# Expert tiles in pairs inside the attention stage: eight pairs in its prologue, five in each of its first 12 units

## The chip, the cores and the metric

One core of one Trainium2 chip. The metric is the device time of one execution of the whole program in microseconds. A core has five engines with a queue of instructions each: TensorE (PE; its weight loads are shown apart as PEld), VectorE (DVE), ScalarE (ACT), GpSimd (POOL) and SyncE (SP, which here issues DMAs).

## The reference, cut to what matters

```python
xn = layernorm(x)                         # x: 8 x 1024 x 256
# attention: 16 heads of 16, rotary q and k, relative position bias, causal
q, k, v = split_heads(xn @ Wq, xn @ Wk, xn @ Wv)
q, k = rope(q), rope(k)
attn = softmax(where(causal, q @ k.T / sqrt(16) + rel_emb[buckets], -1e9))
s = merge_heads(attn @ v) @ Wo
# experts: 8, two per token, weights w from a softmax over the router's logits
ffn = sum over e of w[:, e] * ((silu(xn @ Wg[e].T) * (xn @ Wu[e].T)) @ Wd[e].T)
out = x + s * silu(ffn)
```

## The kernel before, in words

Four stages run one after the other, each a function with its own program for every engine.

`phase_a` normalizes 8 blocks of 1024 tokens, works out the router's two experts per token, and scatters every token (POOL, L238) into a queue in device memory that is sorted by expert (`queue_x`); it also writes `xn` transposed (`xT`) and a table with the row and the expert of each of 136 expert tiles of 128 tokens (`tile_table`). Its SP also loads the weights of all eight experts.

`phase_b` (L467) runs the 136 expert tiles from resident weights, `b_ps` being its PSUM. One tile is: load of 128 rows (SP, L524), transposes, gate and up product (L589: two matmuls of 512 columns, four records in the trace), tanh on ACT (L644), two vector steps (L673, L678), transposes, down product (L607), copy, store to `tiles_y`. It is software-pipelined: between the parts of one tile PE does parts of its neighbours. Its SP loads the tables that attention needs (`att_wqkv`, cos, sin, the skewed bias rows) beside the tiles.

`phase_c` (L699) is attention in 32 units: 8 blocks times 4 groups of 4 heads. What a unit does is written out by hand as a plan that every engine follows. `OWN` holds the unit's own 50 steps, 39 pieces (scores of one key tile by one head or two: PE product at L1076, bias on DVE at L1213, exponential on ACT at L1274) and 11 products with the values (`pv`, L1087). Work for later units is put in at given steps, through a ring of three PSUM banks that PE takes strictly in turn: the row maxima of the next unit (`MAX_AT`; scores at L1057, maximum on DVE at L1183), the transposes of q and k of the unit after (`QKT_AT`), the projections of the unit three ahead (`PROJ_AT`). PE's instruction for a ring bank waits until the user three places before has let it go. SP moves small rows (`c_part` into `c_qst` and `c_kst`) and the maxima (`c_mpart`), POOL does the rotation (`rope`, L1333 to L1343), the splitting of q and k into bf16 terms, and the scaling of the result (`norm`). One gate per unit runs on POOL: gather the two expert rows of 256 tokens (L1362 to L1370), weight them (L1379), add (L1385), wait for ACT's tanh (L1281), two more steps (L1388, L1390). These lines set where the work sits:

```python
        QKT_AT = (10, 14)
        PROJ_AT = (18, 26, 39, 44)
        MT_AT = 47
        GATE_AT = 30
        START = -3
```

Units -3 to -1 are the prologue: they hold only the work for later units, none of their own. `phase_d` (L1479 on) multiplies by Wo, by the gates and adds x.

## Time and profile before

| | us |
|---|---|
| three runs, median | 2111.69 |
| three runs, from and to | 2111.18 to 2116.74 |
| profiled execution as timed | 2113.51 |
| its span in the trace | 2111.7 |
| PE busy | 1761.2 (83%) |
| DVE busy | 1513.8 (72%) |
| ACT busy | 1056.6 (50%) |
| POOL busy | 952.2 (45%) |

The page cuts the span into 40 slices of 52.8 us. PE and its clock read, in tenths:

```profile
PE   4352699999996898998898899899889889988767
PEclk8555799999997799999999999999999999999889
```

Read from the left: four slices of the first stage (4352, with the clock near half), the experts with seven 9s and the clock at 9, a dip to 6 at the change to attention, then a row of 8 and 9, and the output stage. A share of a whole span mixes these stages; what a change costs is read from the stretch that it touches.

### The profile page before, as it was taken

How to read it: one execution, taken by the hardware profiler on the slowest of the kernel's cores; microseconds unless marked ns; L12 is line 12 of the kernel's file. 1: busy time of each engine (PE TensorE's matmuls, PEld its weight loads, DVE VectorE, ACT ScalarE, POOL GpSimd, SP SyncE). 2: the span in 40 equal slices, each digit the busy share in tenths (PEclk: the TensorE clock that was granted, in tenths of full speed). 3: DMA queues.
4: the chain of work that ended last, by engine and by line, in shares of the span. 5: the costliest groups of instructions: out<-in, count | busy, mean ns of one | idle time of the engine just before them, and what ended most of it. 6: DMA issues, size and time to landing. Idle time of an engine off the chain costs nothing. (4 is left out here: it accounts for less than half of the span.)

```text
span 2111.7 us, 41982 instructions
## 1 busy us (share of the span) xinstructions
PE 1761.2 (83%) x10133; PEld 941.6 (45%) x10134; DVE 1513.8 (72%) x4710; ACT 1056.6 (50%) x2307; POOL 952.2 (45%) x1018
## 2 busy tenths in 40 slices
PE   4352699999996898998898899899889889988767
PEld 3351366666664343444444344444344444442255
DVE  5565233333436899898899889889899888989445
ACT  1010233333332366766676666576667667666522
POOL 2776211111115356556456556546545655553200
PEclk8555799999997799999999999999999999999889
DMA  5775333322223443443363353344345344433099
GB/s 180 253 275 195 130 112 105 107 91 86 88 82 53 55 83 69 72 83 65 62 100 55 69 96 57 68 88 70 62 82 81 52 89 73 64 64 59 26 321 326
DMA packets 178699, 219.04 MB, mean 104 GB/s; under 512 B 60567, under 2 KB 136602, under 8 KB 176460
## 3 DMA queue, kind: packets, MB, share of 16 engines
q1 hardware_dynamic: 159308, 164.84, 36.1%
q0 software_dynamic: 19200, 51.93, 7.0%
q8 instruction: 85, 1.39, 0.3%
q14 instruction: 106, 0.87, 0.2%
HBM read 95.70 MB, written 76.69 MB: 82 GB/s over the span
## 5 line engine op out<-in xcount | busy, mean ns | idle before, releaser
L1274 ACT ACTIVATE c_prob<-c_ps 128x512 f32<-128x512 f32 (+2 forms) x1248 | 646.2, 568 | 250.9 <-DVE c_ps L1213 226.3
L1076 PE MATMUL c_ps<-c_qst,c_kst 99*128 99x512 bf16 (+3 forms) x1536 | 437.7, 337 | 38.2 <-ACT c_prob L1274 25.1
L1213 DVE TENSOR_TENSOR c_ps<-c_ps,att_bias 128x240 f32<-128x240 f32 (+2 forms) x896 | 379.7, 437 | 109.9 <-PE c_ps L1076 100.9
L1057 PE MATMUL c_ps<-c_kst,c_qst 96*128 96x512 bf16 (+3 forms) x1536 | 419.6, 341 | 35.8 <-issue 18.8
L1183 DVE CUSTOM_DVE_ANT_1 c_ps<-c_ps,att_biasT 128x512 f32<-128x512 f32 x600 | 408.0, 707 | 17.0 <-PE c_ps L1057 14.3
L1087 PE MATMUL c_ps<-c_prob,c_vst 128*32 128x512 f32 (+3 forms) x3072 | 330.0, 502 | 44.4 <-ACT c_prob L1274 42.6
L1076 PEld LDWEIGHTS c_ps<-c_qst,c_kst 99*128 99x128 bf16 x1536 | 135.4, 98 | 393.9 <-ACT c_prob L1274 197.6
L589 PE MATMUL b_ps<-ffn_wgu,b_xT 128*128 x544 | 258.4, 598 | 0.8 <-ACT b_xT L637 0.4
L673 DVE SCALAR_TENSOR_TENSOR b_ga<-b_th,b_ps 128x256 f32<-128x256 f32 x136 | 57.2, 421 | 275.5 <-ACT b_th L644 275.5
L562 POOL DMA_DIRECT2D tiles_y<-b_y x136 | 73.5, 540 | 349.4 <-DVE b_y L686 349.0
L1057 PEld LDWEIGHTS c_ps<-c_kst,c_qst 96*128 96x128 bf16 x1536 | 140.0, 99 | 173.1 <-DVE c_mp L1183 51.8
L1188 DVE TENSOR_REDUCE c_mp<-c_ps 128x1 f32<-128x384 f32 (+3 forms) x352 | 216.8, 632 | 0.0
L1039 PE MATMUL c_ps<-att_wqkv,att_xT 128*128 128x192 f32 x1024 | 192.0, 333 | 5.5 <-PEq L470 5.4
L1039 PEld LDWEIGHTS c_ps<-att_wqkv,att_xT 128*128 128x128 f32 x1024 | 178.7, 195 | 18.8 <-issue 5.8
L1183 DVE CUSTOM_DVE_ANT_0 c_ps<-c_ps,att_biasT 128x256 f32<-128x256 f32 (+2 forms) x424 | 163.3, 428 | 23.0 <-PE c_ps L1057 21.2
L1350 POOL TENSOR_TENSOR c_rest<-c_rest,c_part 128x512 f32<-128x512 f32 x64 | 73.9, 1155 | 219.8 <-ACT c_rest L1257 219.8
L238 POOL DMA_INDIRECT queue_x<-a_xn,a_slot x128 | 124.8, 975 | 83.9 <-issue 38.5
L1370 POOL DMA_INDIRECT c_y<-tiles_y,c_row_now x128 | 123.4, 964 | 58.8 <-issue 32.8
L644 ACT ACTIVATE b_th<-b_ps 128x256 f32<-128x256 f32 x136 | 52.1, 383 | 189.0 <-PE b_ps L589 189.0
L1183 DVE DVE_READ_ACCUMULATOR2_ANT c_mp<- 128x1 f32 x1024 | 142.2, 139 | 0.0
L607 PE MATMUL b_ps<-ffn_wd,b_hT 128*128 x544 | 139.9, 380 | 0.5 <-ACT b_hT L651 0.5
L1087 PEld LDWEIGHTS c_ps<-c_prob,c_vst 128*32 128x32 f32 x3072 | 60.8, 108 | 150.9 <-ACT c_prob L1274 87.0
(142 smaller groups left out, 2223.5 us busy)
## 6 DMA issues: line engine op xcount, KB each, us to landing
c_qst<-c_part SPq DMA_DIRECT2D x192, 128.0 KB, 4.6
c_kst<-c_part SPq DMA_DIRECT2D x192, 128.0 KB, 5.8
b_xt<-queue_x SPq DMA_DIRECT2D x136, 128.0 KB, 2.1
tiles_y<-b_y POOLq DMA_DIRECT2D x136, 128.0 KB, 2.2
a_xb<-in_x SPq DMA_DIRECT2D x8, 1024.0 KB, 6.3
xT<-a_xT SPq DMA_DIRECT2D x8, 1024.0 KB, 12.0
att_xT<-xT SPq DMA_DIRECT2D x8, 1024.0 KB, 5.8
gate<-c_z SPq DMA_DIRECT2D x32, 256.0 KB
```

Of the source, the lines that this page charges most:

```text
L238: nc.gpsimd.indirect_dma_start(xs[:, :], bass.IndirectOffsetOnAxis(ap=slot[:, j, c * T + t:c * T + t + 1], axis=0), xn[:, j, t, :], None). ...
L589: ins = M.matmul(gu_ps[:, j % 2, :], xT[:, j % 2, k, :], wgu[:, bass.ds(e, 1), k, :].rearrange("p o n -> p (o n)"), start=(k == 0), stop=( ...
L607: ins = M.matmul(y_ps[:, j % 2, 0:D], hT[:, j % 2, k, :], wd[:, bass.ds(e, 1), k, :].rearrange("p o n -> p (o n)"), start=(k == 0), stop=( ...
L1039: ins = M.matmul(bank[:, t * 256:t * 256 + 3 * G * HD], xT[:, k, (2 * p + t) * P:(2 * p + t + 1) * P], wqkv[:, k, j % NG, :], start=(k == ...
L1057: ins = M.matmul(bank[:, c:c + keys], qst[0:KROWS, j % NG, h, qt * P:(qt + 1) * P], kst[0:KROWS, j % NG, h, k0:k0 + keys], start=True, sto ...
L1076: ins = M.matmul(st_ps[q % NS][:, at:at + e - c], kst[0:KROWS + MROWS, j, h, kt * P:(kt + 1) * P], qst[0:KROWS + MROWS, j, h, kt * P + c:k ...
L1087: ins = M.matmul(o_ps[32 * h:32 * h + 32, c0:c1], vst[:, g, kt, h, :], prob[:, (kt * G + h) % PS, c0 - kt * P:c1 - kt * P], start=(kt == 0 ...
L1183: ins = V.tensor_tensor_reduce(out=scores, in0=scores, in1=table, scale=1.0, scalar=LOWEST, op0=ALU.add, op1=ALU.max, accum_out=out[:, h, ...
L1188: ins = V.tensor_reduce(out[:, :, 1], bank, AX.X, ALU.max)
L1213: V.tensor_tensor(near, near, bias[:, j * G + h:j * G + h + per, 0:w], ALU.add).then_inc(biased, 1)
L1274: nc.scalar.activation(prob[:, at:at + per, c:e], st_ps[q % NS][:, 0:per * (e - c)].rearrange("p (h k) -> p h k", h=per), ACT.Exp).then_in ...
L1370: nc.gpsimd.indirect_dma_start(y[:, c, t, :], None, ys[:, :], bass.IndirectOffsetOnAxis(ap=row_now[:, c, t:t + 1], axis=0)).then_inc(y_loa ...
```

## The change

`phase_b` is gone. Its 136 tiles become 68 pairs inside `phase_c`, as further users of the ring: one bank for the transposes of both tiles, one for each gate and up product, one for the transposes of the results, one for both down products. `FIRST` puts pairs 0 and 1 into unit -3, 2 and 3 into unit -2 and 4 to 7 into unit -1. Each of units 0 to 11 gets five pairs, which start at steps 0, 8, 16, 24 and 32 and end 13 steps later (`FFN_BASE`, `FFN_AT`). Weights are no longer resident: SP loads those of a pair's two experts for every pair (2 x 512 KB and 2 x 256 KB), into one buffer for each, and reads the expert and row numbers from the table before. `c_shared` is one buffer for the rows, the tanh and the result of a pair, and in later units for the gate.

Since the gates need all experts, units 0 to 15 have none, and units 16 to 31 have two each, at steps 30 and 43. Attention's tables are loaded in `phase_a`, the expert weights no longer are. The tables for the rotation shrink to one head and POOL reads them by broadcast; two more buffers are shared to make room.

```diff
+            for dst, name in ((att["wqkv"], "wqkv"), (att["cos"], "cos"), (att["sin"], "sin")):
+                sp.dma_start(dst[:], cst[name]).then_inc(att["loaded"], 16)
             sp.wait_ge(f_ready, 1)
...
-            def for_later(blk):
-
-                sp.dma_start(ffn["wgu"][:, bass.ds(blk, 1)], cst["wgu"][:, bass.ds(blk, 1)]).then_inc(ffn["loaded"], 16)
-                sp.dma_start(ffn["wd"][:, bass.ds(blk, 1)], cst["wd"][:, bass.ds(blk, 1)]).then_inc(ffn["loaded"], 16)
...
+            skewed = (frow_dram.rearrange("n p r -> n (p r)")[:, P - 1:P - 1 + P * (NREL - 1)]
+                      .rearrange("n (p r) -> n p r", p=P))
             for j in range(2):
                 sp.wait_ge(xT_stored[j], 16 * (B // 2))
+            sp.dma_start(att["xT"][:], xT_dram[0]).then_inc(att["loaded"], 16)
+            sp.wait_ge(f_stored, 16 + 16 * B)
+            for h in range(H):
+                sp.dma_start(att["biasT"][:, h + 1, :], skewed[2 * h + 1, :, 0:2 * P]).then_inc(att["tables"][h // G], 16)
+                sp.dma_start(att["bias"][:, h, :], skewed[2 * h, :, 0:WB]).then_inc(att["tables"][h // G], 16)
+            for j in range(2):
                 sp.wait_ge(slot_stored[j], 32 * (B // 2))
-            sp.wait_ge(f_stored, 16 + 16 * B)
...
-def phase_b(nc, cst, ffn, att, frow_dram, xT_dram, xs, ys, tab):
...
-        GATE_AT = 30
-
+        STACK_AT = (17, 21, 26)
+        CTX_AT = 9
+        GATE_AT = (30, 43)
...
+        MU = 5
+        NM = NX // 2
+        NF = 3 * NG
+        NGATE = 4 * NG
+        FIRST = {-3: (0, 1), -2: (2, 3), -1: (4, 5, 6, 7)}
+        FFN_BASE = (0, 8, 16, 24, 32)
+        FFN_AT = (("load", 0), ("x", 3), ("load_d", 3), ("gu0", 5), ("gu1", 7), ("h", 9), ("y", 11), ("store", 13))
+        FFN_RING = ("x", "gu0", "gu1", "h", "y")
...
+        def mac(u, k):
+
+            if isinstance(u, int) and u < 0:
+                return FIRST[u][k]
+            return u * MU + (MF + k)
...
+            whole = ("load", "x", "load_d", "gu0", "gu1", "h", "y", "store")
+            if u == -3:
+                return (ffn(0, "load") + ring(PROJ) + ffn(0, *whole[1:]) + ffn(1, *whole))
+            if u == -2:
+                return (ffn(0, "load") + ring(QKT) + [("stack", 0)] + ffn(0, "x", "load_d")
+                        + [("p1", 0), ("p1", 1), ("stack", 1)] + ffn(0, "gu0", "gu1") + [("stack", 2)]
+                        + ring(PROJ) + ffn(0, "h", "y", "store") + ffn(1, *whole))
+            return (ffn(0, *whole) + ffn(1, *whole) + ffn(2, "load")
+                    + ring(QKT) + [("stack", 0)] + ffn(2, "x", "load_d")
+                    + [("p1", 0), ("p1", 1), ("stack", 1)] + ffn(2, "gu0", "gu1") + [("stack", 2)]
+                    + ffn(2, "h", "y", "store") + ffn(3, *whole) + ring(MAXI[:12]) + ring(PROJ) + ring(MAXI[12:])
+                    + [("ring", ("mT",)), ("m",)])
...
+            if u >= 1:
+                todo.append((CTX_AT, ("ctx",)))
+            if u < NF:
+                for k, base in enumerate(FFN_BASE):
+                    todo += [(base + at, ffn_step(k, name)) for name, at in FFN_AT]
+                todo += [(at, ("ring", ("skip",))) for at in (30, 37)]
+            elif u >= NGATE:
+                todo += [(GATE_AT[0], ("gate", 0)), (GATE_AT[1], ("gate_store", 0)), (GATE_AT[1], ("gate", 1))]
...
+            if u < NU - 1:
+                out.append(("m",))
+            if u >= NGATE:
+                out.append(("gate_store", 1))
+            return out
...
+        LOOPS = ((1, NF // NG), (NF // NG, NGATE // NG), (NGATE // NG, B - 1))
...
+            def experts(m):
+                return [nc.sync.value_load(tab[0:1, 1, bass.ds(m * 2 + a, 1)], min_val=0, max_val=E - 1)
+                        for a in range(2)]
+
+            def ffn_load(m):
+
+                rows = [nc.sync.value_load(tab[0:1, 0, bass.ds(m * 2 + a, 1)], min_val=0, max_val=NROW - P)
+                        for a in range(2)]
+                which = experts(m)
...
+                for a in range(2):
+                    sp.dma_start(fx[:, a, :], xs[bass.ds(rows[a], P), :]).then_inc(fx_loaded, 16)
+                for a in range(2):
+                    if later(m, 1):
+                        sp.wait_ge(fh_ready, m * 2 - 1 + a)
+                    sp.dma_start(wgu[:, a], cst["wgu"][:, bass.ds(which[a], 1)].rearrange("p o k n -> p (o k) n")
+                                 ).then_inc(wgu_loaded[a], 16)
+
+            def ffn_load_d(m):
+                which = experts(m)
+                if later(m, 1):
+                    sp.wait_ge(fy_ready, m)
+                for a in range(2):
+                    sp.dma_start(wd[:, a], cst["wd"][:, bass.ds(which[a], 1)].rearrange("p o k n -> p (o k) n")
+                                 ).then_inc(wd_loaded[a], 16)
+
+            def ffn_store(m):
+                sp.wait_ge(fy_ready, m + 1)
+                sp.dma_start(ys[bass.ds(m * 2 * P, 2 * P), :].rearrange("(t p) d -> p t d", p=P), fy[:]
+                             ).then_inc(fy_stored, 16)
...
+                    m = mac(w, it[1])
+                    if it[2] == "x":
+                        pe.wait_ge(fT_ready, m * 2 + 1)
+                    elif it[2] == "h":
+                        pe.wait_ge(fT_ready, m * 2 + 2)
+                    elif it[2] == "y":
+                        pe.wait_ge(fy_ready, m + 1)
+                    else:
+                        pe.wait_ge(fh_ready, m * 2 + (1 if it[2] == "gu0" else 2))
+                elif it[0] != "skip":
+                    pe.wait_ge(max_done, (w + 1) * NMAX + (MAXI.index(it) + 1))
...
+                    a = 0 if name == "gu0" else 1
+                    pe.wait_ge(fT_ready, m * 2 + 1)
+                    pe.wait_ge(wgu_loaded[a], m * 16 + 16)
+                    for k in range(KD):
+                        ins = M.matmul(bank, fT[:, a, k, :], wgu[:, a, k, :], start=(k == 0), stop=(k == KD - 1))
+                ins.then_inc(ring_full, 1)
...
+            def swiglu(m, a, bank):
+
+                v.wait_ge(fth_ready, m * 2 + a + 1)
+                V.scalar_tensor_tensor(out=fth[:, a, :], in0=fth[:, a, :], scalar=1.0, in1=bank[:, 0:F],
+                                       op0=ALU.add, op1=ALU.mult).then_inc(fga_ready, 1)
+                v.wait_ge(fga_ready, m * 2 + a + 1)
+                V.tensor_tensor(fh[:, a, :], bank[:, F:2 * F], fth[:, a, :], ALU.mult).then_inc(fh_ready, 1)
...
+            def copy_y(m, bank):
+                if later(m, 1):
+                    v.wait_ge(fy_stored, m * 16)
+                V.tensor_copy(fy[:].rearrange("p t d -> p (t d)"), bank).then_inc(fy_ready, 1)
...
             def body(u):
-                gather(u)
                 if later(u, 1):
-                    norm(u - 1, u == 1 if isinstance(u, int) else False)
+                    norm(u - 1)
+                split(u + 2)
+                rope(u + 3)
+
+            def body_gate(u):
+                g = u * 2 - 2 * NGATE
+                gather(g)
+                norm(u - 1)
                 if not (isinstance(u, int) and u + 2 >= NU):
                     split(u + 2)
-                gate(u, 0)
-                gate(u, 1)
+                gate(g, 0)
+                gate(g, 1)
+                gather(g + 1)
                 if not (isinstance(u, int) and u + 3 >= NU):
-                    rope(u + 3)
+                    rope(u + 3, (0,))
+                gate(g + 1, 0)
+                gate(g + 1, 1)
+                if not (isinstance(u, int) and u + 3 >= NU):
+                    rope(u + 3, (1,))
...
-            with pool.Fori(2, NU - 3) as u:
+            with pool.Fori(2, NGATE) as u:
                 body(u)
+            pool.wait_ge(yrow_ready, 4)
+            pool.wait_ge(fy_stored, 16 * NM)
+            with pool.Fori(NGATE, NU - 3) as u:
+                body_gate(u)
...
-            phase_c(nc, att, xT_dram, ctx_dram, slots_dram, dl_dram, unused, ys, gate_dram)
+            att["tables"] = [to_c.enter_context(nc.semaphore(f"att_tables{n}")) for n in range(NG)]
+            phase_a(nc, x, cst, att, xs, xT_dram, slots_dram, dl_dram, fvec_dram, frow_dram, tab, unused)
+            phase_c(nc, cst, att, xT_dram, ctx_dram, slots_dram, dl_dram, unused, tab, xs, ys, gate_dram)
             phase_d(nc, x, cst, att["ident"], ctx_dram, gate_dram, out)
 
```

**SP in the prologue.** Before, this is what SP issues right after the two tables at attention's start:

```order
L983 DMA c_slot<-slots 128x8x16
L984 DMA c_dl<-logit_diff 128x8x8
L969 DMA c_qst<-c_part 16x4x1024 [waits c_p0_ready]
L969 DMA c_qst<-c_part 16x4x1024 x2
L969 DMA c_kst<-c_part 16x4x1024 x3
L969 DMA c_qst<-c_part 16x4x1024 [waits c_p1_ready]
```

With the change, this stands in SP's queue at each pair of the prologue:

```order
L874 DMA tiles_y<-c_fy 128x2x256 [waits c_fy_ready]
L851 TENSOR_LOAD tile_table
...
L857 ISA [waits c_fT_ready]
L857 DMA c_shared<-queue_x 128x256
...
L861 ISA [waits c_fh_ready]
L861 DMA c_wgu<-in_wgu 128x1024
L861 ISA [waits c_fh_ready]
L861 DMA c_wgu<-in_wgu 128x1024
...
L869 DMA c_wd<-in_wd 128x512
...
L869 DMA c_wd<-in_wd 128x512
L874 DMA tiles_y<-c_fy 128x2x256 [waits c_fy_ready]
```

The store of one pair (`tiles_y`, L874), which waits for the copied result `c_fy`, stands ahead of every load of the next one; before, SP had only attention's own rows there.

**PE at the start of a unit** (L1076, then L1006, is a piece's score product; L1057, then L987, one for a maximum). Before:

```order
L1076 MATMUL c_ps<-c_qst,c_kst 128x512 [waits c_m_loaded,c_vones,c_kones]
L1076 MATMUL c_ps<-c_qst,c_kst 128x512
L1057 MATMUL c_ps<-c_kst,c_qst 128x384 [waits c_max_done]
L1076 MATMUL c_ps<-c_qst,c_kst 128x512
L1057 MATMUL c_ps<-c_kst,c_qst 128x384 [waits c_max_done]
L1057 MATMUL c_ps<-c_kst,c_qst 128x512 [waits c_max_done]
L1076 MATMUL c_ps<-c_qst,c_kst 128x512 [waits c_exped] x2
L1057 MATMUL c_ps<-c_kst,c_qst 128x512 [waits c_max_done]
L1076 MATMUL c_ps<-c_qst,c_kst 128x512 [waits c_exped] x2
L1057 MATMUL c_ps<-c_kst,c_qst 128x512 [waits c_max_done]
L1076 MATMUL c_ps<-c_qst,c_kst 128x512 [waits c_exped] x2
L1057 MATMUL c_ps<-c_kst,c_qst 128x512 [waits c_max_done]
```

With the change, in units 0 to 11, from the same place:

```order
L987 MATMUL c_ps<-c_kst,c_qst 128x384 [waits c_max_done]
L1006 MATMUL c_ps<-c_qst,c_kst 128x512
L987 MATMUL c_ps<-c_kst,c_qst 128x384 [waits c_max_done]
L987 MATMUL c_ps<-c_kst,c_qst 128x512 [waits c_max_done]
L940 MATMUL c_ps<-att_ident,c_shared 128x128 [waits c_fx_loaded,c_max_done]
...
L1006 MATMUL c_ps<-c_qst,c_kst 128x512 [waits c_exped] x2
L987 MATMUL c_ps<-c_kst,c_qst 128x512 [waits c_max_done]
L960 MATMUL c_ps<-c_wgu,c_fT 128x512 [waits c_wgu_loaded0,c_fT_ready,c_max_done]
...
L1006 MATMUL c_ps<-c_qst,c_kst 128x512 [waits c_exped] x2
...
L960 MATMUL c_ps<-c_wgu,c_fT 128x512 [waits c_wgu_loaded1,c_fT_ready,c_max_done]
...
L1006 MATMUL c_ps<-c_qst,c_kst 128x512 [waits c_exped] x2
...
L946 MATMUL c_ps<-att_ident,c_shared 128x128 [waits c_fh_ready,c_max_done]
```

Between pieces and maxima now stand the pair's transposes (L940), its two gate and up products (L960), each behind its weights, and the transposes of the result (L946).

**POOL in a unit with gates** (L1379 to L1390, then L1360 to L1370, is the gate; L1336 to L1343, then L1313 to L1325, is half a rotation). Before:

```order
L1379 TENSOR_TENSOR c_y<-c_y,c_w_now 128x1024 [waits c_y_loaded]
...
L1385 TENSOR_TENSOR c_z<-c_y 128x512 [waits c_g_stored]
...
L1388 TENSOR_TENSOR c_y<-c_y,c_z 128x512 [waits c_th_ready]
L1390 TENSOR_TENSOR c_z<-c_z,c_y 128x512 [waits c_z_step]
...
L1336 TENSOR_TENSOR c_ra<-c_qkf,att_cos 128x512 [waits c_qk_ready]
L1340 TENSOR_TENSOR c_rb<-c_qkf,att_sin 128x8x32 x2
...
L1343 TENSOR_TENSOR c_qkf<-c_ra,c_rb 128x512 [waits c_rope_step]
...
L1336 TENSOR_TENSOR c_ra<-c_qkf,att_cos 128x512 [waits c_qk_ready]
```

With the change, in units 16 to 31:

```order
L1360 TENSOR_TENSOR c_shared<-c_shared,c_w_now 128x1024 [waits c_y_loaded]
...
L1365 TENSOR_TENSOR c_shared<-c_shared 128x512 [waits c_g_stored]
L1368 TENSOR_TENSOR c_shared<-c_shared 128x512 [waits c_th_ready]
L1370 TENSOR_TENSOR c_shared<-c_shared 128x512 [waits c_z_step]
...
L1343 COPY c_row_now<-c_yrow 128x4
...
L1351 DMA c_shared<-tiles_y,c_row_now 128x256 [waits c_now_ready]
...
L1313 TENSOR_TENSOR c_ra<-c_qkf,att_cos 128x512 [waits c_qk_ready]
...
L1325 TENSOR_TENSOR c_qkf<-c_ra,c_rb 128x512 [waits c_rope_step]
...
L1360 TENSOR_TENSOR c_shared<-c_shared,c_w_now 128x1024 [waits c_y_loaded]
...
L1365 TENSOR_TENSOR c_shared<-c_shared 128x512 [waits c_g_stored]
L1368 TENSOR_TENSOR c_shared<-c_shared 128x512 [waits c_th_ready]
...
L1313 TENSOR_TENSOR c_ra<-c_qkf,att_cos 128x512 [waits c_qk_ready]
```

A second gather and half of the rotation now stand between the two gates, and the other half of the rotation comes after the second gate.

## Rows read from the trace of the kernel before

**Rows 1.** Stretches: us, busy PE, PEld, DVE, ACT, POOL (count), clock, DMA, GB/s.
```profile
122.00:144.00 22.00, 10.75 (x50) 10.14 (x50) 13.41 (x62) 2.44 (x5) 15.52 (x16) 0.50 0.72 261
260.00:600.00 340.00, 340.00 (x1348) 209.49 (x1347) 132.13 (x337) 114.30 (x337) 60.77 (x113) 1.00 0.30 97
683.00:718.00 35.00, 28.67 (x89) 11.91 (x87) 27.12 (x97) 5.08 (x14) 16.48 (x18) 0.60 0.42 61
1000.00:2000.00 1000.00, 885.88 (x5826) 404.94 (x5823) 871.43 (x2718) 666.10 (x1362) 545.69 (x539) 0.97 0.40 70
```

**Rows 2.** One line: count, ns min/median/max, first and last start us.
```profile
L589 PE MATMUL b_ps<-ffn_wgu,b_xT x544: 592/592/1217, 229.5 to 641.7; 128*128 x182
...
L1221 DVE RECIPROCAL c_rs<-c_ps x32: 341/350/358, 760.1 to 2005.6; 128x32 f32<-128x32 f32 x32
```

**Rows 3.** Order of time, seams: start us, us, engine, line, operation [idle before].
```profile
651.51 0.40 SPq L983 DMA_DIRECT2D c_slot<-slots  x1
...
719.59 1.01 PE L1076 MATMUL c_ps<-c_qst,c_kst 99*128 99x512 bf16 x2 [0.99 <-DMA c_qst<-c_mpart]
...
2011.26 0.50 SPq L1479
```

**Rows 4.** Order of time, SP's loads as the experts start; then the DMA view.
```profile
225.39 3.70 SPq L524 DMA_DIRECT2D b_xt<-queue_x  x4
...
229.13 0.43 SPq L545 DMA_DIRECT2D att_wqkv<-in_wqkv  x1
...
att_wqkv<-in_wqkv SPq DMA_DIRECT2D x1, 768.0 KB, 4.6
```

**Rows 5.** Order of time, the first two expert tiles.
```profile
229.53 3.78 PE L589 MATMUL b_ps<-ffn_wgu,b_xT 128*128 x4 [0.28 <-issue]
...
233.35 0.38 ACT L644 ACTIVATE b_th<-b_ps 128x256 f32<-128x256 f32 x1 [2.39 <-PE b_ps L589]
...
233.40 1.88 PE L589 MATMUL b_ps<-ffn_wgu,b_xT 128*128 x4
...
233.76 0.42 DVE L673 SCALAR_TENSOR_TENSOR b_ga<-b_th,b_ps 128x256 f32<-128x256 f32 x1 [32.74 <-ACT b_th L644]
234.22 0.42 DVE L678 TENSOR_TENSOR b_h<-b_ps,b_ga 128x256 f32<-128x256 f32 x1
```

**Rows 6.** Order of time, VectorE and the maxima at attention's start.
```profile
655.19 13.71 DVE L1132 MEMSET c_kst<- 3x16384 bf16 x1 [3.47 <-issue]
...
682.37 0.30 DVE L1161 COPY c_yw<-c_w 128x64 f32<-128x64 f32 x2
...
682.69 0.58 PE L1057 MATMUL c_ps<-c_kst,c_qst 96*128 96x128 bf16 x4 [1.74 <-DMA c_kst<-c_part]
```

**Rows 7.** Order of time, POOL, ACT and PE about two gates.
```profile
1223.41 1.90 POOL L1379 TENSOR_TENSOR c_y<-c_y,c_w_now 128x1024 f32<-128x1024 f32 x1
1225.47 1.27 POOL L1385 TENSOR_TENSOR c_z<-c_y 128x512 f32<-128x512 f32 x1 [0.16 <-POOL c_y L1379]
...
1228.33 0.62 ACT L1281 ACTIVATE c_y<-c_z 128x512 f32<-128x512 f32 x1
...
1229.02 1.26 POOL L1388 TENSOR_TENSOR c_y<-c_y,c_z 128x512 f32<-128x512 f32 x1 [2.28 <-ACT c_y L1281]
1230.37 1.28 POOL L1390 TENSOR_TENSOR c_z<-c_z,c_y 128x512 f32<-128x512 f32 x1
1231.61 1.27 POOL L1336 TENSOR_TENSOR c_ra<-c_qkf,att_cos 128x512 f32<-128x512 f32 x1
...
1234.33 1.28 POOL L1343 TENSOR_TENSOR c_qkf<-c_ra,c_rb 128x512 f32<-128x512 f32 x1
...
1236.55 0.87 ACT L1274 ACTIVATE c_prob<-c_ps 128x384 f32<-128x384 f32 x2 [0.47 <-DVE c_ps L1213]
...
1242.23 0.18 POOL L1362 CAST c_row_now<-c_yrow 128x4 uint32 x1
...
1247.18 0.95 POOL L1370 DMA_INDIRECT c_y<-tiles_y,c_row_now  x1 [0.30 <-issue]
```

More of the change, by code:

```diff
@@ L152, in phase_a @@
         dummy_done = sem("dummy_done")
+        far_zero = sem("far_zero")
         CST = 16 * 7
@@ L911, in ring_of @@
-        def ring_of(u):
-            return [st[1] for st in plan_of(u) if st[0] == "ring"]
-        NI = len(ring_of(1))
-        assert NI % NR == 0 and all(len(ring_of(u)) == NI for u in (-1, 0, 1))
-        NFILL = sum(len(ring_of(u)) for u in range(START, -1))
-        def ring_no(u, r):
-            if isinstance(u, int) and u < -1:
-                return sum(len(ring_of(w)) for w in range(START, u)) + r
-            short = NI - len(ring_of(NU - 3)) if isinstance(u, int) and u == NU - 2 else 0
-            return u * NI + (NI + NFILL - short + r)
@@ new lines, in before @@
+        def before(rep, r):
+            n = first_no[rep] + r - NR
+            return (ring_seq[n][0] - rep, ring_seq[n][1]) if n >= 0 else None
+        LOOPS = ((1, NF // NG), (NF // NG, NGATE // NG), (NGATE // NG, B - 1))
+        for lo, hi in LOOPS:
+            for u in range(lo * NG, hi * NG):
+                rep = lo * NG + u % NG
+                assert plans[u] == plans[rep]
+                assert (first_no[u] - first_no[rep]) % NR == 0
+                assert all(before(u, r) == before(rep, r) for r in range(NR))
```

587 lines of the change are left out of this document (239 added, 348 removed).

## The prediction

> **What bounds the kernel now.** I read the page's slices first, then a table by stretches, then one expert tile, one attention unit and the two seams in order of time. The stretches [rows 1] show two regimes with the same busiest engine. In the expert stage PE is busy 340.00 us of 340; nothing else is near (VectorE 132, ScalarE 114). In attention PE is busy 885.88 us of 1000 and VectorE 871.43. So the expert stage has no idle PE to give away, and attention has at most 11.4% of it.
>
> The units of work: an expert tile takes (641.7 - 229.5) / 135 = 3.05 us of PE [rows 2], so a pair takes 6.1. An attention unit takes (2005.6 - 760.1) / 31 = 40.2 us [rows 2], of which PE is busy 0.886 x 40.2 = 35.6. The seams [rows 3, 4]: the expert stage issues its first load at 225.4, attention its first at 651.5, the first probability piece of unit 0 runs at 719.6, the output stage starts at 2011.3. So the sum for before is 225.4 + 426.1 (experts) + 68.1 (attention's prologue) + 1291.7 (32 units and the end) + 100.4 (output) = 2111.7, the span. The profiled execution took 2113.51 us as timed, the median of three runs is 2111.69; I make the sum against the span, and the median lies on it.
>
> **The change part by part.**
>
> *Experts as a stage of their own.* Gone: -426 us, from 225.4 to 651.5, weights' wait and seam included.
>
> *Eight pairs in the prologue.* This is where I expect the first loss. The order shows that SP stores pair m and only then issues the loads of pair m+1, and the store waits for that pair's copied result; PE, too, has nothing between two pairs. So pairs 1 to 7 are strictly one after the other, loads included. One pair, from the copied result of the last: four table reads and four loads on SP. Before, one read and one load take 3.70 / 4 = 0.93 us [rows 4], a plain load issue 0.43; a read is then about 0.5, and four reads, two row loads and the first weight load take some 4.1 us. The weights land after about 4.1 more: a 768 KB load landed in 4.6 [rows 4], these are 512 KB with two loads ahead of them. That is 8.2. Then PE's own time of the pair without its first transposes, 5.7 of the 6.1 with the clock at 2.4 GHz, twice that at 1.2: the stage's first gate/up took 3.78, the next 1.88 [rows 5]. In between tanh and two vector steps, 0.38 + 0.42 + 0.42 with hand-overs 1.6, and two copies of 512 columns, some 0.8 each by tanh's 0.38 for 256 [rows 5]. Sum 8.2 + 5.7 + 1.6 + 1.6 = 17.1 warm, 22.8 cold. PE works some 6 us in each such round. In the blocks of the first stage, where it is busy 10.75 us of 22 in bursts, the granted clock is 0.50; in the prologue's stretch of maxima, busy 28.67 of 35, it is 0.60 [rows 1]. The cold end is the nearer: I take 20, and 7 x 20 = 140 (range 120 to 160).
>
> The clock is one place where a page speaks against the change. The Trainium skill ("TensorE: Matmul & The Clock Gate", section "HAM oscillation — how this bites in real kernels") describes a loop whose matmuls per round are shorter than the wait for the next weights: the clock falls in every wait and each round starts cold. The first stage's 0.50 agrees [rows 1]; by that rule alone all seven pairs would take the cold 22.8 and the sum would be 20 us longer.
>
> Pair 0 waits for something else. VectorE begins attention with a fill of 13.71 us and the decoding of the tables, done at 682.4 + 0.3, 31 us after the start [rows 6]; before, that lay beside the prologue's first loads. Now the two vector steps of pair 0 stand behind it. I allow 28 us (the decoding stood beside a busy POOL before) and 6 for the rest of the pair: 34. The projections of a unit stand between gate/up and the transposes of pair 2, and two more transposes ahead of pairs 2 and 6: 6 us. The maxima of unit 0 up to the first piece take 719.6 - 682.7 = 37 as before [rows 3, 6]. Prologue: 34 + 140 + 6 + 37 = 217 against 68.1: **+149** (range 125 to 175).
>
> *Five pairs in each of units 0 to 11.* PE gets 10 x 3.05 = 30.5 us per unit. Floor: PE never idles, 35.6 + 30.5 = 66.1. Added as they stand: 40.2 + 30.5 = 70.7. Above that come waits inside a pair: between gate/up of its second tile and the transposes of its result stand only two pieces and one maximum, three matmuls of 0.2 to 0.4 us, while tanh and two vector steps take some 1.6 [rows 5], in queues that also hold biases and maxima. I take 0.5 us of wait per pair, 2.5 per unit: 73. VectorE gets 10 x (0.42 + 0.42) and five copies, some 12 us on its 35, far below 73; the gate work that leaves these units was on POOL, busy 546 of 1000 [rows 1], and gives nothing back. So 12 x (73 - 40.2) = **+394** (range 12 x 66.1 to 12 x 80: 311 to 478). Weight traffic: 1.5 MB per pair, again for every pair. Each half of the gate/up weights has one buffer, free when the vector steps of the last pair are done and wanted some 8 us later; a 768 KB load landed in 4.6 us [rows 4]. I cost it at nothing, covered by those 8 us; if the cover is gone, see the rivals.
>
> *Two gates in each of units 16 to 31.* The second loss. ScalarE now has two tanh per unit, the second behind three pieces of key tile 5. Before, tanh ran at 1228.33 and the third of those exponentials started at 1236.55 [rows 7], so ScalarE comes to the second tanh at about 1237.0. POOL must do four things in between [rows 7]: the second half of the first gate, from 1229.02 to 1231.65; a new gather, 1242.23 to 1248.13 = 5.9; half a rotation, 1231.61 to 1235.61 = 4.0; the first half of the second gate, 1223.41 to 1226.74 = 3.3. It is done at 1231.65 + 13.2 = 1244.9. ScalarE's queue is in order: behind the waiting tanh stands the last exponential of key tile 5, and PE's product of that tile waits for it, with the row of maxima for the next unit queued behind it. So the unit is longer by 1244.9 - 1237.0 + 0.6 for tanh itself = 8.5, less about 1.2 that VectorE catches up: 7.3. POOL is then free some 3 us into the next unit, and its next due work comes later. Units 29 to 31 have no rotation in the way: 3.3. Sum 13 x 7.3 + 3 x 3.3 = 105; the rotation now reads its tables by broadcast, a form whose length no row shows, so 3 us per unit either way. I take **+105** (range 55 to 150). Units 12 to 15 have neither and stay at 40.2.
>
> *Moved into the first stage.* The bias tables are loaded at its end, 32 issues, while POOL still scatters; the stage ends with POOL, which puts the experts' weights out of the way of its scatters: between -8 and +4, I take -4. Output stage unchanged.
>
> Sum: 2111.7 - 426 + 149 + 394 + 105 - 4 = 2329.7, **2330 us**, 10% slower.
>
> **The rivals.**
>
> *A. The second tanh doesn't wait,* because POOL's new forms are faster or PE works ahead: the +105 falls, 2225. For it: POOL idles almost half of a unit now. Against: the four steps stand in one row and add up to 15.8 us where 8.7 are free.
>
> *B. Weights arrive late.* In attention the DMA engines are already 0.40 busy at 70 GB/s [rows 1]; five pairs add about 10 MB per unit, and SP's stacks of small rows stand between the weight loads. At 2.4 us per pair a unit takes 85: +144, 2474. Against: the expert stage moved 97 GB/s at a share of 0.30 [rows 1].
>
> *C. Faster: pairs fill what is idle, everywhere.* One mechanism: queues run far enough ahead that only PE's own time counts. A prologue pair costs 6.1 (8 x 6.1 = 49 in place of 149), a unit 66.1 (+311), the second gate nothing: 2111.7 - 426 + 49 + 311 - 4 = 2042. It decides once all waits together are under 70 us. Against: SP's order in the prologue forbids it, and one fT, one fx and one fh buffer hold one pair.
>
> The Trainium skill ("Perfetto Trace Analysis", section "Optimization Strategy") says that interleaving regimes can pay where the most contended engine changes from one to the other; by that rule the time would be nearer 2042. Here the rows name PE in both [rows 1], which leaves 11% of the attention units to win.
>
> *D. The units reach their floor and the rest is as forecast:* 2330 - 12 x 6.9 = 2247.
>
> **How the numbers follow.** Forecast 0.65, A 0.13, B 0.09, D 0.07, C 0.06. The forecast's own bounds are about +-80 (units +-60, prologue +-25, gates +-45, which are independent): 2250 to 2410. A and D lie within 2200; half of B's reach and all of C stay out, so 2200 to 2440. A difference of 0.3% is about what a measurement of this kernel can tell from no change. Faster by more than that: C alone, 0.06; within 0.3%: 0.02, where C falls short; slower 0.92.
>
> **What would show it.** Right: SP idle at the store of each prologue pair with PE idle 8 us or more per pair and the clock near half; 17 to 23 us from pair to pair; units 0 to 11 at 68 to 79 with PE above 0.9; in units 16 to 31 ScalarE idle some 7 us before its second tanh, released by POOL, and PE idle behind it. Wrong: gate/up of the prologue starting without waiting for weights; PE in units 0 to 11 waiting for weight loads by more than 1 us per pair (B); no idle time before the second tanh (A); units at 66 (D).

## The result and the profile after

The changed kernel takes 2481.64 us (median of four runs, 2473.96 to 2488.71) against 2111.43: a ratio of 1.1748, 95% interval 1.1707 to 1.1788. The forecast was 2330 with a range of 2200 to 2440, so the time is slower, as forecast, but by 370 us in place of 218, and outside the range.

The page of the changed kernel, its span and the two lines of slices for PE and its clock (40 slices, here of 62 us):

```profile
span 2479.8 us, 39347 instructions
...
PE   4432556988888889888888889977788778877757
...
PEclk6555776999999999999999999988888778888879
```

No row of 9s stands out any more: after the prologue (2556, the clock at 5 to 7) PE is at 8, in two slices at 9, for the units with pairs, at 9 for the four plain units, and at 7 to 8 in the units with gates, where the clock now falls to 7 and 8. The seams in order of time (start, us, engine, line, work): attention's first load, the first piece of unit 0, the output stage's first load.

```profile
216.06 0.40 SPq L877 DMA_DIRECT2D c_slot<-slots  x1
...
430.01 1.01 PE L1006 MATMUL c_ps<-c_qst,c_kst 99*128 99x512 bf16 x2 [1.00 <-DMA c_qst<-c_mpart]
...
2378.95 0.40 SPq L1471 DMA_DIRECT2D d_cx<-context  x1
```

The reciprocal that ends each unit (L1156), as a line's summary (count, ns, first and last start), of units 0 to 11 and of units 15 to 31:

```profile
L1156 DVE RECIPROCAL c_rs<-c_ps x12: 347/352/358, 512.5 to 1432.5; 128x32 f32<-128x32 f32 x12
...
L1156 DVE RECIPROCAL c_rs<-c_ps x17: 354/358/358, 1589.8 to 2373.8; 128x32 f32<-128x32 f32 x17
```

The same line of the kernel before, for the same units:

```profile
L1221 DVE RECIPROCAL c_rs<-c_ps x12: 342/350/358, 760.1 to 1206.2; 128x32 f32<-128x32 f32 x12
...
L1221 DVE RECIPROCAL c_rs<-c_ps x17: 341/351/358, 1370.0 to 2005.6; 128x32 f32<-128x32 f32 x17
```

And a stretch of the kernel before from unit 0's end to unit 11's (length, then busy PE first):

```profile
760.06:1206.20 446.14, 398.09 (x2653) 187.52 (x2654) 396.00 (x1246) 299.50 (x616) 257.26 (x255) 0.98 0.43 75
```

With [rows 3] and [rows 4] this gives the whole difference of the two spans, 2479.8 - 2111.7 = 368.1:

| | predicted | its bounds | measured |
|---|---|---|---|
| first stage | -4 | -8 to +4 | 216.1 - 225.4 = -9.3 |
| expert stage gone | -426 | | -426.1 |
| prologue | +149 | +125 to +175 | 213.9 - 68.1 = +145.8 |
| units 0 to 11 | +394 | +311 to +478 | (1432.5 - 430.0) - (1206.2 - 719.6) = +515.9 |
| units 12 to 15 | 0 | | 157.3 - 163.8 = -6.5 |
| units 16 to 31 | +105 | +55 to +150 | 784.0 - 635.6 = +148.4 |
| end and output | 0 | | 106.0 - 106.1 = -0.1 |

One row carries most of the miss: units 0 to 11, 122 us above the forecast and 38 above its upper bound. The stretches of the changed kernel (prologue; units 1 to 11; 12 to 15; eleven of the units with gates; columns as in [rows 1]):

```profile
216.00:430.00 214.00, 122.23 (x363) 67.65 (x364) 66.98 (x170) 29.39 (x70) 32.33 (x34) 0.72 0.34 94
512.50:1432.50 920.00, 786.81 (x3971) 399.90 (x3969) 530.50 (x1521) 403.48 (x825) 140.48 (x143) 0.96 0.57 152
1432.50:1589.80 157.30, 142.30 (x967) 66.12 (x966) 143.46 (x451) 106.90 (x220) 53.33 (x56) 1.00 0.38 56
1638.98:2190.00 551.02, 434.05 (x2652) 203.95 (x2651) 400.04 (x1243) 304.08 (x627) 355.39 (x364) 0.84 0.39 75
```

A unit with pairs takes 920.0 / 11 = 83.6 us. PE is busy 71.5 of them (forecast 66.1) and idle 12.1 (forecast 73 - 66.1 = 6.9); before, it was idle (446.1 - 398.1) / 11 = 4.4 per unit. So the pairs did not fill idle time, they brought more of it, and about half of the miss is idle time (5.2) and half busy time (5.4).

**The prologue**, PE and then SP about one pair (start, us, work, and in brackets the idle time before it):

```profile
298.10 1.09 PE L940 MATMUL c_ps<-att_ident,c_shared 128*128 128x128 f32 x4 [6.48 <-DMA c_shared<-queue_x]
301.07 6.09 PE L960 MATMUL c_ps<-c_wgu,c_fT 128*128 128x512 f32 x8 [1.88 <-DMA c_wgu<-in_wgu]
...
309.99 1.97 PE L953 MATMUL c_ps<-c_wd,c_fT 128*128 128x256 f32 x8 [0.72 <-issue]
318.54 1.09 PE L940 MATMUL c_ps<-att_ident,c_shared 128*128 128x128 f32 x4 [6.59 <-DMA c_shared<-queue_x]
...
292.37 0.41 SPq L874 DMA_DIRECT2D tiles_y<-c_fy  x1
295.44 0.87 SPq L857 DMA_DIRECT2D c_shared<-queue_x  x2
```

From one pair's first transposes to the next's it is 20.4 us. SP stores at 292.4, reads four numbers and issues the rows only at 295.4; PE gets them at 298.1 after 6.5 us of nothing. It then starts at the low clock, 1.2 of 2.4 GHz (6.09 for the eight gate/up records, 3.67 where it is warm, as in the run on the prologue below) and is warm again for the last product (1.97). Over the whole prologue the granted clock is 0.72.

**A unit with pairs**, PE at its first pair in order of time:

```profile
597.43 0.63 PE L940 MATMUL c_ps<-att_ident,c_shared 128*128 128x128 f32 x4 [2.20 <-DMA c_shared<-queue_x]
...
599.33 3.60 PE L960 MATMUL c_ps<-c_wgu,c_fT 128*128 128x512 f32 x4 [0.63 <-DMA c_wgu<-in_wgu]
...
603.47 1.88 PE L960 MATMUL c_ps<-c_wgu,c_fT 128*128 128x512 f32 x4
```

PE's longest sums of waits from 600 to 1430 us, ten units (us in total, times, longest), and SP's wait for the maxima there:

```profile
PE c_ps L946 <- DVE c_shared L1164: 32.0, 40, 1.1
PE c_ps L940 <- DMA c_shared<-queue_x: 19.7, 8, 3.6
...
PE c_ps L960 <- DMA c_wgu<-in_wgu: 9.1, 11, 1.4
...
SPq L831 <- DVE c_mpart L1142: 37.3, 10, 4.0
```

No wait is long. PE waits for the vector steps four times per unit (32.0 / 40 = 0.8), and at a unit's start for the rows of its first pair (19.7 / 8 = 2.5), since SP stands at the load of the maxima (L831) until the unit before is over and only then issues them. That gap also costs the clock: behind it the first gate/up product takes 3.60 here, where a warm one takes 1.88; it takes 3.5 to 3.8 in nine of units 1 to 11. The waits of 0.8 us inside the pairs show nothing of the kind: the first gate/up product of the next pair, behind such a wait, takes 1.98.

**A unit with gates**, POOL, ACT and PE in order of time; the first row is the last one's product in a unit without such a wait:

```profile
668.48 0.85 PE L1017 MATMUL c_ps<-c_prob,c_vst 128*32 128x384 f32 x8
...
1670.15 0.95 POOL L1351 DMA_INDIRECT c_shared<-tiles_y,c_row_now  x1 [0.30 <-issue]
1671.12 1.10 POOL L1313 TENSOR_TENSOR c_ra<-c_qkf,att_cos 128x512 f32<-128x512 f32 x1
...
1674.69 1.89 POOL L1360 TENSOR_TENSOR c_shared<-c_shared,c_w_now 128x1024 f32<-128x1024 f32 x1
...
1678.04 0.63 ACT L1238 ACTIVATE c_shared<-c_shared 128x512 f32<-128x512 f32 x1 [7.63 <-POOL c_shared L1365]
...
1679.10 1.51 PE L1017 MATMUL c_ps<-c_prob,c_vst 128*32 128x384 f32 x8 [7.54 <-ACT c_prob L1231]
```

This is the chain of the forecast: gather, half a rotation, half a gate on POOL, ScalarE idle 7.63 us before the second tanh, PE idle 7.54 behind it.

### The profile page after: what moved, and what is told of

Same layout as the page of the kernel before. It is cut to its first block and busy times, and to the rows that moved or that the text cites. A ratio compares the mean times of both kernels' runs of the same rounds, so it can differ in the third digit from the quotient of the medians.

```text
span 2479.8 us, 39347 instructions
## 1 busy us (share of the span) xinstructions
PE 1889.4 (76%) x10133; PEld 976.6 (39%) x10133; DVE 1516.0 (61%) x4642; ACT 1051.5 (42%) x2171; POOL 857.7 (35%) x882
## 3 DMA queue, kind: packets, MB, share of 16 engines
q8 instruction: 92, 1.51, 0.3%
## 5 line engine op out<-in xcount | busy, mean ns | idle before, releaser
L1231 ACT ACTIVATE c_prob<-c_ps 128x512 f32<-128x512 f32 (+2 forms) x1248 | 666.2, 567 | 415.6 <-DVE c_ps L1148 384.5
L1017 PE MATMUL c_ps<-c_prob,c_vst 128*32 128x512 f32 (+3 forms) x3072 | 352.4, 534 | 171.1 <-ACT c_prob L1231 158.8
L1006 PE MATMUL c_ps<-c_qst,c_kst 99*128 99x512 bf16 (+3 forms) x1536 | 449.4, 345 | 21.4 <-ACT c_prob L1231 14.6
L987 PE MATMUL c_ps<-c_kst,c_qst 96*128 96x512 bf16 (+3 forms) x1536 | 432.8, 349 | 31.6 <-DVE c_mp L1118 10.1
L960 PE MATMUL c_ps<-c_wgu,c_fT 128*128 128x512 f32 x544 | 302.2, 686 | 26.4 <-DMA c_wgu<-in_wgu 20.1
L1006 PEld LDWEIGHTS c_ps<-c_qst,c_kst 99*128 99x128 bf16 x1536 | 141.4, 101 | 364.3 <-issue 179.2
L1161 DVE SCALAR_TENSOR_TENSOR c_shared<-c_shared,c_ps 128x256 f32<-128x256 f32 x136 | 57.3, 421 | 357.3 <-ACT c_shared L1258 357.3
L1313 POOL TENSOR_TENSOR c_ra<-c_qkf,att_cos 128x512 f32<-128x512 f32 x64 | 70.1, 1096 | 535.9 <-ACT c_qkf L1204 535.2
L987 PEld LDWEIGHTS c_ps<-c_kst,c_qst 96*128 96x128 bf16 x1536 | 142.7, 102 | 198.8 <-DVE c_mp L1118 49.4
L960 PEld LDWEIGHTS c_ps<-c_wgu,c_fT 128*128 128x128 f32 x544 | 108.3, 216 | 170.9 <-issue 128.3
L1258 ACT ACTIVATE c_shared<-c_ps 128x256 f32<-128x256 f32 x136 | 52.1, 383 | 245.7 <-PE c_ps L960 245.1
L953 PE MATMUL c_ps<-c_wd,c_fT 128*128 128x256 f32 x544 | 135.8, 393 | 11.3 <-issue 7.9
```

Source lines behind the costliest of these rows:

```text
L953: ins = M.matmul(bank[:, a * D:(a + 1) * D], fT[:, a, k, :], wd[:, a, k, :], start=(k == 0), stop=(k == KD - 1))
L960: ins = M.matmul(bank, fT[:, a, k, :], wgu[:, a, k, :], start=(k == 0), stop=(k == KD - 1))
L987: ins = M.matmul(bank[:, c:c + keys], qst[0:KROWS, j % NG, h, qt * P:(qt + 1) * P], kst[0:KROWS, j % NG, h, k0:k0 + keys], start=True, sto ...
L1006: ins = M.matmul(st_ps[q % NS][:, at:at + e - c], kst[0:KROWS + MROWS, j, h, kt * P:(kt + 1) * P], qst[0:KROWS + MROWS, j, h, kt * P + c:k ...
L1017: ins = M.matmul(o_ps[32 * h:32 * h + 32, c0:c1], vst[:, g, kt, h, :], prob[kt % 2][:, h, c0 - kt * P:c1 - kt * P], start=(kt == 0), stop= ...
L1231: nc.scalar.activation(prob[kt % 2][:, h:h + per, c:e], st_ps[q % NS][:, 0:per * (e - c)].rearrange("p (h k) -> p h k", h=per), ACT.Exp).t ...
```

## The experiments

What was open after this: why units 0 to 11 take 83.6 us and not 73. Rival B had a total (2474) near the measured one, with late weights as its cause; against it stood waits inside the pairs and at the units' seam. The first three runs tell these apart, each with one edit. The first eight versions ran once each, so their stretches are read against those that an edit leaves alone: units 1 to 11 take 82.9 to 83.7 us in the four runs that do not touch them, units 16 to 31 49.0 to 49.1 in theirs.

**Fewer bytes of weights.**

```diff
+                nu = F // 4 if later(m, 1) else 2 * F
...
-                    sp.dma_start(wgu[:, a], cst["wgu"][:, bass.ds(which[a], 1)].rearrange("p o k n -> p (o k) n")
+                    sp.dma_start(wgu[:, a, :, 0:nu], cst["wgu"][:, bass.ds(which[a], 1)].rearrange("p o k n -> p (o k) n")[:, :, 0:nu]
```

(The down weights likewise.)

> From the second pair on, SP loads only an eighth of each weight tile (the rest is left as the first pair had it, so the experts' products are not the reference's); every load, wait and product keeps its place. In the changed kernel the span is 2479.8 us, units 1 to 11 take 83.6 us each, and PE waits for weights 9.1 us in about ten units and 10.2 us in the prologue. Rival B (weights late): units fall to about 73 us, the span to about 2350. Theory of waits inside the pair (a pair's own chain and the unit's seam, not the bytes): units 82 to 83, prologue some 10 us shorter, span about 2455.

Measured: span 2462.9, units 1 to 11 (1414.0 - 512.9) / 11 = 81.9 us, the prologue unchanged at 214.0, where some 10 us less had been expected. Rival B falls: with an eighth of the bytes a unit is 1.7 us shorter, not 10. The reciprocals of units 0 to 11 in this run:

```profile
L1158 DVE RECIPROCAL c_rs<-c_ps x12: 347/349/358, 512.9 to 1414.0; 128x32 f32<-128x32 f32 x12
```

PE's waits over the same stretch as above:

```profile
PE c_ps L948 <- DVE c_shared L1166: 32.0, 40, 1.1
PE c_ps L942 <- DMA c_shared<-queue_x: 20.8, 8, 3.4
```

The waits for the vector steps and for the first rows stand there as before. In the prologue PE's waits for the gate/up weights, 10.2 us in seven rounds, give way to 0.7 before each product, but what that saves goes into products at the low clock: three of the seven down products take 3.6 us in place of 1.97, where it had been one, and the rounds stay at 20 us. What makes the rounds is shown by the run on the prologue below.

**The next unit's first load ahead of the maxima.**

```diff
-                    todo += [(base + at, ffn_step(k, name)) for name, at in FFN_AT]
+                    todo += [(base + at, ffn_step(k, name)) for name, at in FFN_AT if (k, name) != (0, "load")]
+            if u < NF - 1:
+                out.append(("ffn_next",))
             if u < NU - 1:
                 out.append(("m",))
...
+                    elif st[0] == "ffn_next":
+                        ffn_load(mac(u + 1, 0))
```

> The load of a unit's first pair is issued at the end of the unit before, ahead of SP's wait for the maxima, in place of behind it (units 0 to 11; the loop over blocks 1 and 2 is written out for that). Theory that SP's order at the seam costs: PE's wait for the rows at the unit's start (2.2 us in unit 1, 19.7 us in about ten units), for the first weights (0.6) and the gate/up product at the low clock (3.60 against 1.88) go: 3 to 5 us per unit, 83.6 to about 79.5, span 2425 to 2445. Rival (the time is in the pairs themselves): under 1 us per unit, span above 2468.

```profile
L1160 DVE RECIPROCAL c_rs<-c_ps x12: 346/349/359, 513.5 to 1400.0; 128x32 f32<-128x32 f32 x12
```

Measured: units (1400.0 - 513.5) / 11 = 80.6, the low end of what was expected; the span, 2454.1, is 9 us above its range. The wait for the rows is gone from PE's list of waits, but part of it came back one place further:

```profile
PE c_ps L950 <- DVE c_shared L1168: 33.4, 40, 1.1
PE c_ps L1010 <- DMA c_qst<-c_mpart: 17.2, 9, 3.0
```

Now the maxima stand behind the load on SP, and the next unit's first pieces (L1010 here) wait for them, 1.9 us each time. The load has to go ahead of the last pair's store too, as in the last run below.

**The two gate/up products together.**

```diff
-        FFN_AT = (("load", 0), ("x", 3), ("load_d", 3), ("gu0", 5), ("gu1", 7), ("h", 9), ("y", 11), ("store", 13))
+        FFN_AT = (("load", 0), ("x", 3), ("load_d", 3), ("gu0", 5), ("gu1", 5), ("h", 9), ("y", 11), ("store", 13))
```

> The second gate/up product of each pair moves from step 7 to step 5, right behind the first, so four steps of other work stand between it and the transposes of the result in place of two. Theory that the missing fill costs: PE's waits for the vector steps' result at the transposes (32.0 us in about ten units) and in the ring (8.4 + 7.4) go, 3 to 5 us per unit, 83.6 to about 79.5, span 2425 to 2445. Rival (the ring of three banks takes the wait over): the two products hold two of three banks, the maxima wait, 0 to 1 us per unit, span above 2468.

```profile
L1156 DVE RECIPROCAL c_rs<-c_ps x12: 348/349/357, 515.8 to 1399.1; 128x32 f32<-128x32 f32 x12
```

Measured: span 2447.0, 2 us above the expected range, units (1399.1 - 515.8) / 11 = 80.3. The 32.0 us of waits of the transposes of the result no longer show in PE's list; its two other waits for the same vector steps, 8.4 and 7.4, stay, though they were expected to go. So two steps of other work were too few to cover tanh and two vector steps ahead of the transposes, and four are enough. The clock of these units stays at 0.96, so the waits of 0.8 us had not lowered it.

**All three.**

> The three edits to the units together: an eighth of the weights' bytes from the second pair on (so the experts' products are not the reference's), the next unit's first load ahead of the maxima, the two gate/up products together. Alone they took units 1 to 11 from 83.6 us to 81.9, 80.6 and 80.3. Theory that these are three separate waits: they add up, 83.6 - 1.7 - 3.0 - 3.3 = 75.6, span about 2390. Rival (one wait behind the other, so that the next takes over): 78 or more. What is left above the 66.1 of PE's own time in the rows of before is then neither bytes nor these waits; theory for that: a pair costs PE more than 6.1 us when its products stand alone between other work, PE busy stays near 70 us per unit.

The reciprocals of units 0 to 11, the first gate/up products of unit 1, and a stretch of units (columns as in [rows 1]):

```profile
L1162 DVE RECIPROCAL c_rs<-c_ps x12: 352/354/358, 507.9 to 1333.5; 128x32 f32<-128x32 f32 x12
```

```profile
511.63 3.67 PE L966 MATMUL c_ps<-c_wgu,c_fT 128*128 128x512 f32 x8
```

```profile
510.00:1330.00 820.00, 744.53 (x3946) 389.56 (x3944) 526.66 (x1492) 398.94 (x820) 139.63 (x142) 1.00 0.34 76
```

Measured: span 2384.1, units (1333.5 - 507.9) / 11 = 75.1; added up, 75.6 was expected. The three do not stand in for each other. What is left is close to the forecast's 73: PE is busy 744.53 / 820 x 75.1 = 68.2 and idle 6.9, just the forecast's idle time, and the clock is 1.00 in place of 0.96: in every one of units 1 to 11 the first eight gate/up records now take 3.67.

**Prologue: loads ahead of the store.**

```diff
-                return (ffn(0, "load") + ring(PROJ) + ffn(0, *whole[1:]) + ffn(1, *whole))
+                return (ffn(0, "load") + ring(PROJ) + ffn(0, *rest_) + ffn(1, "load") + ffn(0, "store")
+                        + ffn(1, *rest_) + last + ffn(1, "store"))
```

(`rest_` is a pair without load and store, `last` the next unit's first load; units -2 and -1 likewise.)

> In the prologue the loads of each next pair are issued ahead of the store of the pair before, which waits for the copied result; nothing else moves. The changed kernel's prologue takes 213.9 us from attention's start to the first piece, its pairs 20 us each, of which PE waits 6.5 us for the rows and 1 to 2 us for the weights. Theory that SP's order makes the pairs serial: 6 to 9 us less for each of seven pairs, prologue 150 to 170 us. Rival (the clock makes the round, and shorter waits leave it cold; the bytes' 4 us stay in the way): under 3 us each, prologue above 195. The units stay at 83.6.

In order of time, attention's first load, two gate/up products and the first piece:

```profile
224.29 0.40 SPq L881 DMA_DIRECT2D c_slot<-slots  x1
...
302.39 3.67 PE L966 MATMUL c_ps<-c_wgu,c_fT 128*128 128x512 f32 x8 [0.72 <-ACT c_fT L1261]
...
313.67 3.67 PE L966 MATMUL c_ps<-c_wgu,c_fT 128*128 128x512 f32 x8 [0.72 <-ACT c_fT L1261]
...
389.08 1.01 PE L1012 MATMUL c_ps<-c_qst,c_kst 99*128 99x512 bf16 x2 [0.99 <-DMA c_qst<-c_mpart]
```

Measured: prologue 389.1 - 224.3 = 164.8 in place of 213.9; 49 us, 7 per pair. Where rounds follow without a wait for the rows, as these two, the gate/up records take 3.67 and one round follows the other in 11.3 us. So SP's order made the pairs serial. The clock of the prologue rose only from 0.72 to 0.77; PE still waits 2 to 4 us for rows or down weights at other pairs.

**Three runs on the second tanh.** First, POOL does half of the second gate ahead of the half rotation.

```diff
-                if not (isinstance(u, int) and u + 3 >= NU):
-                    rope(u + 3, (0,))
                 gate(g + 1, 0)
+                if not (isinstance(u, int) and u + 3 >= NU):
+                    rope(u + 3, (0,))
```

> In units 16 to 31 POOL does the first half of the second gate ahead of the half rotation, not behind it. In the changed kernel ScalarE waits 7.6 us there before the second tanh and a unit takes 49.5 us against 39.3 without gates. Theory that POOL's row of work is the wait: it falls by the rotation's 3.6 us (1671.1 to 1674.7), a unit to about 46, the span by some 45 to 55 us, to about 2430, and the clock rises from 0.84. Rival (the gathered rows land late and POOL waits for them there): less than 1 us per unit, span above 2465.

The reciprocals of units 15 to 31, then POOL's wait for the gathered rows over ten units:

```profile
L1156 DVE RECIPROCAL c_rs<-c_ps x17: 350/358/359, 1592.0 to 2353.0; 128x32 f32<-128x32 f32 x17
```

```profile
POOL c_shared L1360 <- DMA c_shared<-tiles_y,c_row_now: 20.8, 10, 2.8
```

Measured: (2353.0 - 1592.0) / 16 = 47.6 in place of 49.0, between the two theories: POOL now waits about 2 us per unit for the gathered rows, which the rotation had covered. Second, the tanh at step 49 instead of 43; third, the first gate earlier.

```diff
-        GATE_AT = (30, 43)
+        GATE_AT = (30, 49)
```

> The second tanh of units 16 to 31 moves from step 43 to step 49 in ScalarE's queue, behind nearly all of the unit's exponentials; POOL's order is as in the changed kernel. Theory that ScalarE's queue passes POOL's lateness on to PE: POOL is ready some 7.6 us behind step 43, and steps 43 to 49 hold about 5 us of work, so ScalarE waits 2 to 3 us there and a unit takes 43 to 45 us in place of 49.0, span 2400 to 2420, the clock back above 0.9. Rival (POOL itself is the bound: 32 us busy of 49, with its waits): POOL's row shifts into the next unit, which starts late, and a unit stays above 47.

```diff
-        GATE_AT = (30, 43)
+        GATE_AT = (20, 43)
...
                 norm(u - 1)
+                gate(g, 0)
                 if not (isinstance(u, int) and u + 2 >= NU):
                     split(u + 2)
-                gate(g, 0)
```

> In units 16 to 31 the first gate moves ahead: its tanh from step 30 to step 20, and on POOL its first half ahead of the splitting of q and k. The second gather can then be issued some 6 us sooner. Theory as for the run before: the second tanh at step 43 waits 0 to 2 us in place of 7.6, a unit takes 40 to 43 us, span 2360 to 2400. Rival (POOL is the bound, or the splits, which come later by 3.3 us, hold up the next unit): a unit stays above 46.

ScalarE's wait for the second tanh over ten units, and the reciprocals of units 15 to 31, with the tanh at step 49:

```profile
ACT c_shared L1238 <- POOL c_shared L1365: 26.2, 10, 2.7
```

```profile
L1156 DVE RECIPROCAL c_rs<-c_ps x17: 352/358/358, 1597.8 to 2285.5; 128x32 f32<-128x32 f32 x17
```

The same with the first gate early:

```profile
ACT c_shared L1238 <- POOL c_shared L1365: 20.7, 10, 2.1
```

```profile
L1156 DVE RECIPROCAL c_rs<-c_ps x17: 349/358/359, 1591.1 to 2275.6; 128x32 f32<-128x32 f32 x17
```

Measured: units of (2285.5 - 1597.8) / 16 = 43.0 and (2275.6 - 1591.1) / 16 = 42.8 us, the wait 2.6 and 2.1 us in place of 7.6, the clock of ten such units 0.91 and 0.90 in place of 0.84. With the tanh at step 49 POOL's order is untouched, so POOL is not the bound; ScalarE's queue passed its lateness on.

**Everything that was found, with all bytes.** The first load of the next unit is now issued at step 42, ahead of the last pair's store.

> All of the computation, with the repairs that the single runs showed: loads of the next pair ahead of the store in the prologue; the next unit's first load at step 42, ahead of the last pair's store and of the maxima; the two gate/up products together; the first gate early (tanh at step 20) and the second tanh at step 49. If each gives what it gave alone: prologue 165 us in place of 213.9 (-49), units 0 to 11 -3.0 - 3.3 each (-76; a little more, since the maxima no longer wait behind the load), units 16 to 31 to 41 to 43 us in place of 49.0 (-96 to -128). 2481.6 - 49 - 76 - 112 = about 2245, between 2220 and 2270: still 5 to 7% slower than the kernel before. Rival (one wait takes over from the other, as the tanh's two moves both aim at the same wait): above 2290. If instead the pairs fit into attention's idle time once the waits are gone, under 2150.

The page's span, the reciprocals of units 0 to 11, and a stretch of these units (columns as in [rows 1]):

```profile
span 2209.1 us, 37010 instructions
```

```profile
L1164 DVE RECIPROCAL c_rs<-c_ps x12: 352/356/360, 461.8 to 1292.6; 128x32 f32<-128x32 f32 x12
```

```profile
480.00:1280.00 800.00, 722.96 (x3830) 378.71 (x3832) 511.18 (x1451) 385.88 (x793) 134.81 (x137) 1.00 0.61 168
```

Measured: 2213.67 us (median of four runs) against 2112.72, a ratio of 1.0479 (1.0461 to 1.0496). That is below the range of 2220 to 2270 worked out from the single gains: the two moves of the tanh together gave more than either (units 16 to 31 take 40.8), and the maxima no longer wait. Units 1 to 11 take (1292.6 - 461.8) / 11 = 75.5 with all the weights' bytes, against 75.1 with an eighth of them and the first load at a later place: asked for early enough, the bytes cost no more than the spread of these units between runs.

Even so the change loses 4.8%. By the same sum as above, pairs in units 0 to 11 cost 7.0 us each here (421.6 / 60), in a stage of their own 426.1 / 68 = 6.3. The eight pairs of the prologue, which is 162.9 long here against 68.1, cost 11.9 each. Of the 97 us by which the spans differ (2209.1 - 2111.7), these two excesses make some 45 each, and the units with gates 17; the first stage and units 12 to 15 give 10 back. No version that beats the kernel before came out of these runs.

## Why the prediction was wrong

**The step that failed** is the third term, "Five pairs in each of units 0 to 11", and in it one number: "I take 0.5 us of wait per pair, 2.5 per unit: 73". The unit took 83.6, 10.6 more, and the term missed by 122 of the 150 us by which the span did (2479.8 against 2329.7). The runs divide the 10.6: the three edits together take 8.6 away (1.7 with the bytes, 3.0 with the first load, 3.3 with the products' place, alone). The last 2.1 us are PE's busy time, 68.2 against 66.1, at the same 6.9 of idle time; why PE is busy longer there at a clock of 1.00 no run shows. The weights, which the sum set at nothing, were worth 1.7 us per unit as they were placed, and PE waited 0.9 for them. The forecast had reckoned with the gap between gate/up and the transposes, at 2.5 us per unit where 3.2 were measured (32.0 in ten units). It had left out two other waits for the same vector steps (1.6 per unit) and the seam between two units (2.0 for the first rows), although it had read the same order in the prologue: here, too, SP's queue holds a waiting instruction (the maxima) ahead of the next pair's loads. And the price of a pair in PE time was taken from the expert stage, where tiles follow one another at the full clock; behind the gap at a unit's start the clock is low for a while (0.96 on average, 71.5 us busy; with the gaps gone 1.00 and 68.2).

**The prologue** came out close to what was worked out: 34 for pair 0 (measured 248.1 - 216.1 = 32.0, to its store), 140 + 6 for the seven rounds and what stands between them (393.6 - 248.1 = 145.5, to the first maximum), 37 for the maxima (430.0 - 393.6 = 36.4). The wait is the one that was named: SP's store ahead of the loads, PE idle 6.5 + 1.9 us in the round shown. The clock was not as named: 0.72 over the prologue in place of "near half". All seven rounds began at the low clock (5.8 to 6.6 us for the eight gate/up records against 3.67). The Trainium skill ("TensorE: Matmul & The Clock Gate", section "HAM oscillation — how this bites in real kernels") describes such loops, in which each round starts cold after its wait. The cold end of the sum, 22.8 us per round, was too long all the same, since the clock came back inside the round: the down product ran warm (1.97 us) in six of the seven.

**The second tanh** was right in kind, and 43 us too small. The wait was forecast as 1244.9 - 1237.0 = 7.9 and measured as 7.6. Two things were missing: PE, idle that long, runs slower afterwards (8 value products of 384 columns take 1.51 in place of 0.85, the clock is 0.84 on average), so a unit grew by 9.4 in place of 7.3 (PE's busy time per unit of 16 to 31 rose from 35.1 to 38.0). And units 29 to 31 grew by 9 in place of 3.3: ScalarE still waits 6.3 us in each, and POOL, without the rotation, up to 1.9 us for the gathered rows; what makes up the rest stays open.

**The first stage** gained 9.3 us, beyond the bound of 8. It says little: in the nine experiments, where this stage is the same, attention starts between 216.8 and 224.3.

**Rivals.** B, late weights, named 2474, 8 us from the result, and that was luck: it owed its 144 us to transfers, and with an eighth of the bytes the span fell by 17 us. PE's waits for weights, 9.1 us in ten units or 0.2 per pair, stayed below the 1 us that B's own sign asked for. A, C and D fall with the measured waits. By the Trainium skill ("Perfetto Trace Analysis", section "Optimization Strategy") interleaving may pay where the most contended engine changes from one regime to the other. The trace does not contradict this: here PE bounds both stages, and with the waits repaired a pair still costs 7.0 us in attention and 6.3 alone.
